# The order of 19 slots in a routed layer, and the last low half of p in two operations

## What was changed

The order of the slots becomes 14 plain, 4 mixed, 1 plain; before it was 1 mixed, 14 plain, 3 mixed, 1 plain. In each slot's products, the one that reads the low half of the folded weights becomes the third of each three, so that for the first slot only the sixth waits for the last unit's low half; the first slot's other products now wait for all 16 high halves and 15 low ones, where the first slot before waited for the four units of its two experts alone. The subtraction that makes the last tile of p_lo is cut into columns 0 to 255 and 256 to 2047; TensorE's wait ahead of the first two token tiles is met by the first cut, and it waits for the second ahead of the third token tile.

```diff
-        turns = [0] + list(range(NP, NSL - 1)) + list(range(1, NP)) + [NSL - 1]
+        turns = list(range(NP, NSL - 1)) + list(range(NP)) + [NSL - 1]
...
             act.wait_ge(ctxn_done, NS)
-            act.wait_ge(p_lo_ready, NS)
+            act.wait_ge(p_lo_ready, NS + 1)
...
             dve.wait_ge(p_hi_ready, NS)
-            nc.vector.tensor_tensor(p_lo[0:REST, NF, :], prob[0:REST, 0, :], p_hi[0:REST, NF, :],
-                                    ALU.subtract).then_inc(p_lo_ready, 1)
+            for cut in (slice(0, 2 * P), slice(2 * P, T)):
+                nc.vector.tensor_tensor(p_lo[0:REST, NF, cut], prob[0:REST, 0, cut], p_hi[0:REST, NF, cut],
+                                        ALU.subtract).then_inc(p_lo_ready, 1)
...
+            pe.wait_ge(p_lo_ready, NS + 1)
             attend(2, 0, range(7))
...
                 for k in range(KD):
-                    for part, other in ((0, fold_hi), (0, fold_lo), (1, fold_hi)):
+                    for part, other in ((0, fold_hi), (1, fold_hi), (0, fold_lo)):
+                        if n == 0 and m == 3 * KD - 1:
+                            pe.wait_ge(fold_lo_done, NU)
...
-            pe.wait_ge(fold_hi_done, 2 * KD)
-            pe.wait_ge(fold_lo_done, 2 * KD)
             for n in range(NSL):
-                if n == 1:
-                    pe.wait_ge(fold_hi_done, NU)
-                    pe.wait_ge(fold_lo_done, NU)
                 slot_bias(n)
                 if n + 2 < NSL:
                     slot_transposes(n + 2)
+                if n == 0:
+                    pe.wait_ge(fold_hi_done, NU)
+                    pe.wait_ge(fold_lo_done, NU - 1)
                 slot_products(n)
```

## The program it belongs to

```python
x = x + jnp.tanh(g_xattn[0]) * xattn(ctx_1024, layernorm(x))
x = x + jnp.tanh(g_ffn[0]) * ffn(layernorm(x), gate_w, gate_b, expert_w, expert_b, out_w, out_b)

def xattn(enc, dec):                       # softmax over the tokens, for each context row
    a = softmax(jnp.einsum('bed,btd->bet', enc, dec), axis=-1)
    return jnp.einsum('bet,bed->btd', a, enc)

def ffn(x, ...):
    idx = jnp.argmax(xt @ gate_w + gate_b, axis=-1)
    all_out = jnp.einsum('td,edh->teh', xt, expert_w) + expert_b[None]
    sel = the row of all_out that idx picks
    return sel @ out_w + out_b
```

## The kernel as it stood

| | |
|---|---|
| time, median of 3 runs | 219.65 us (219.64 to 219.75) |
| the profiled execution's own time | 219.72 us |
| its span in the profile | 218.0 us |
| mean granted clock of TensorE | 0.995 |
| PE busy | 201.4 us (92%) |
| DVE busy | 163.4 us (75%) |
| POOL busy | 153.3 us (70%) |
| ACT busy | 113.0 us (52%) |

### Its profile

How to read it: one execution, slowest core, us unless ns; L and a number is a source line. 1 busy time by engine, 2 the same in 40 slices (tenths; PEclk the granted TensorE clock), 3 DMA queues, 4 the chain that set the end, 5 groups by cost and what they waited for, 6 DMA issues and landing times.

```text
span 218.0 us, 5190 instructions
## 1 busy us (share of the span) xinstructions
PE 201.4 (92%) x1546; PEld 144.5 (66%) x1546; DVE 163.4 (75%) x523; ACT 113.0 (52%) x174; POOL 153.3 (70%) x200
## 2 busy tenths in 40 slices
PE   1999989999999999989999999999999999996980
PEld 1995434444443444778888979889999889685730
DVE  1699676989899998986887867677686895785860
ACT  2256595878778777855433334433344334653500
POOL 2357958989999866792969867888777820077773
PEclk9999999999999999999999999999999999999997
DMA  5999999991000050010024031331302313466321
GB/s 163 373 322 342 319 309 295 299 309 45 0 0 0 12 180 0 3 55 7 0 101 124 24 124 38 134 105 40 122 24 85 107 58 103 118 186 207 105 90 48
DMA packets 24700, 27.11 MB, mean 124 GB/s; under 512 B 2644, under 2 KB 23080, under 8 KB 24682
## 3 DMA queue, kind: packets, MB, share of 16 engines
q1 hardware_dynamic: 22730, 22.40, 34.7%
q0 software_dynamic: 1680, 4.22, 5.4%
q10 hardware_dynamic: 272, 0.26, 0.5%
HBM read 12.65 MB, written 13.76 MB: 121 GB/s over the span
## 4 chain that ended last, share of the span: by engine, by line
PE 57%; DVE 14%; POOL 8%; issue 6%; SPq 5%; DMA 4%; ACT 3%; POOLq 1%; DVEq 0%; ACTq 0%
PE ps L1044 21%; PE ps L1127 21%; PE ps L1068 4%; PE ps L1103 4%; SPq L344 3%; SPq L345 2%; DMA p_lo<-sorted_rows 2%; DVE smax L719 2%; PE ps L1262 2%; ACT prob L537 2%; DMA xr<-in_x_dram 2%; PE ps L1031 2%; POOL p_lo L397 2%; PE ps L1137 2%; POOL out_dram L493 1%
## 5 line engine op out<-in xcount | busy, mean ns | idle before, releaser
L1127 PE MATMUL ps<-cT_hi,p_hi 128*128 128x256 f16 x208 | 56.1, 272 | 0.8 <-DVE p_lo L761 0.8
L1127 PE MATMUL ps<-cT_hi,p_lo 128*128 128x256 f16 x194 | 52.8, 272 | 0.0
L1127 PE MATMUL ps<-cT_lo,p_hi 128*128 128x256 f16 x194 | 52.8, 272 | 0.0
L537 ACT ACTIVATE prob<-ps,nbias 128x2048 f32<-128x2048 f32 (+1 forms) x13 | 25.6, 1968 | 16.2 <-DVE nbias L722 12.7
L472 POOL TENSOR_SCALAR stage<-stage 128x512 f32<-128x512 f32 x16 | 23.9, 1495 | 13.9 <-ACT p_hi L557 7.9
L493 POOL DMA_INDIRECT out_dram<-p_lo x19 | 18.9, 993 | 19.9 <-DVE p_lo L962 14.7
L719 DVE TENSOR_REDUCE smax<-ps 128x2048 f32 (+2 forms) x12 | 27.5, 2291 | 5.2 <-PE ps L1044 5.1
L1044 PE MATMUL ps<-yT_hi,cT_hi 128*128 128x512 f16 (+1 forms) x104 | 28.7, 379 | 1.4 <-ACT prob L537 1.0
L1044 PE MATMUL ps<-yT_hi,cT_lo 128*128 128x512 f16 (+1 forms) x104 | 28.6, 379 | 0.0
L1044 PE MATMUL ps<-yT_lo,cT_hi 128*128 128x512 f16 (+1 forms) x104 | 28.6, 379 | 0.0
L540 ACT ACTIVATE p_hi<-prob 128x2048 f32 (+2 forms) x13 | 24.8, 1911 | 1.3
(11 more groups left out here) (180 smaller groups left out, 458.1 us busy)
## 6 DMA issues: line engine op xcount, KB each, us to landing
sorted_rows<-empty SPq DMA_DIRECT2D x4, 2201.5 KB, 21.7
stage<-in_L_ffn_expert_w_t_dram SPq DMA_DIRECT2D x8, 512.0 KB, 4.1
p_lo<-sorted_rows SPq DMA_DIRECT2D x19, 129.5 KB, 2.1
xr<-in_x_dram SPq DMA_DIRECT2D x3, 512.0 KB, 6.4
ctx<-in_ctx_dram SPq DMA_DIRECT2D x1, 1536.0 KB
stage<-in_ctx_t_dram SPq DMA_DIRECT2D x1, 768.0 KB, 8.8
stage<-in_ctx_t_dram SPq DMA_DIRECT2D x1, 577.0 KB, 9.7
xr<-in_x_dram SPq DMA_DIRECT2D x2, 256.0 KB, 4.1
```

The source lines that it names most:

```text
L537: nc.scalar.activation(prob[0:r, b, :], ps[0:r, 4 * b:4 * b + 4, :].rearrange("p a c -> p (a c)"), ACT.Exp, bias=nbias[0:r, bass.ds(j, 1)] ...
L1127: ins = nc.tensor.matmul(ps[:, C_BANKS[b], 0:D], left[0:right.shape[0], j, bass.ds(i * P, P)], right, start=j == 0 and m == 0, stop=j == N ...
```

## Timing with the edit

The edit saved 0.65% of the run time.

The changed kernel takes 218.31 us (median of 4 runs, 218.31 to 218.39) where the kernel before takes 219.69 us beside it (219.64 to 219.75): a ratio of 0.9935, 95% interval 0.9922 to 0.9947, or 1.38 us less. The profiled execution took 218.31 us, with a span of 216.6 us and a mean granted clock of 0.99.

What follows compares the result with a forecast made beforehand. TensorE feeds every later stage at 97 us, and GpSimd's 19 back-to-back stores set the end, so both gains add: 219.65 - 0.65 - 0.55 = 218.45. Predicted 218.5 us, 8 in 10 between 218.0 and 219.7.

Steps and rivals of the forecast that it cites:

- The step on the cut: Near 97 us: the first cut removes TensorE's 0.81 us wait; the chain through the residual gains about 0.65 us.
- The step on the first store: In the tail: a plain first slot needs one sum, so GpSimd's first store comes about 0.55 us earlier.
- the risk: In the tail: a load as late again, four mixed slots behind it; tail loses about 0.65 us, total near 219.6.

## Review

### Why the prediction held, and which of its terms were off

**The main cause.** The time fell by 1.38 us (219.69 to 218.31). The larger part is TensorE's wait for the last low half of p near 97 us: with the cut of that subtraction alone the kernel took 218.86 us, 0.86 us below the kernel before on the same chip. In TensorE's products the step that held this wait was 1.08 us long and is now 0.11 us. The rest, about 0.5 us (1.38 - 0.86), is what the slots add on top of the cut: a first slot with one sum in place of two, and products that need not wait for the last low half of the folded weights, so that the row of 19 back-to-back stores on GpSimd starts earlier.

**Both act on one chain, and at its start they add exactly.** The start of the first store, counted in one execution of each kernel from the start of the subtraction of p's last low half:

| kernel | first store after | against before |
|---|---|---|
| before | 95.72 us | |
| the cut alone | 94.78 us | -0.94 us |
| the slots alone (new order of slots and products, the subtraction in one operation) | 95.00 us | -0.72 us |
| the whole change, but the old order of the products | 94.50 us | -1.22 us |
| the whole change | 94.06 us | -1.66 us |

From there the account closes: of the 1.66 us, 0.16 us are lost among the stores, and this execution began the subtraction 0.08 us later (94.83 against 94.75 us), which leaves the 1.42 us by which the last store is earlier.

**The step on the cut was right, its size too small.** The prediction said that TensorE's wait of 0.81 us goes, but that VectorE's second cut would hold the residual until about 97.25 us and leave about 0.65 us (97.96 - 97.25 is 0.71). VectorE did hold it, and went on to it without idle time, but it was through sooner: the two cuts took 2.35 us against 2.28 us for one operation, and the residual started at 97.11 us. Counted from the start of the subtraction, the residual came 0.93 us earlier, and in the time the cut alone brought 0.86 us. The attention behind it kept TensorE busy, as the prediction said, so nothing took the gain up.

**The step on the first store was right, its size too small as well.** The prediction gave it 0.55 us, for one sum in place of two. The first store gained 0.72 us: 0.52 us for the second sum, 0.13 us because the mixed slot's first sum had also waited for its products of 512 columns (it began 0.47 us after the start of the VectorE operation ahead of it, the plain slot's 0.34 us after), and 0.07 us because a mixed slot's sum is longer itself (0.48 against 0.41 us). With the old order of the products, and so a wait for all 16 low halves, the first store is 0.44 us later by the count of the table; the plain slot in front alone brings 0.28 us of the 0.72 us, and the rest hangs on reading the last low half late. That kernel took 218.65 us, against 218.43 us for the whole change on the same chip, but the times of the two overlap.

**The loss at the end was left out of the sum.** The prediction took the stores as back to back to the end and kept a late load as the risk. The load was late again (ScalarE idle 1.39 us, VectorE 1.01 us), and two of the last stores waited 0.07 and 0.23 us beyond their normal gap. The reason is a reserve that runs out. A store can start about 0.8 us after its slot's sum has ended, and what a sum is earlier than that is the reserve. Plain slots build it up, since their sums come about 1.05 us apart and the stores 1.29 us; a late load takes some of it; and each mixed slot takes more: after the change their last sums ended 2.22, 1.73, 1.73 and 1.51 us after the sum ahead, so the four took 2.03 us of the reserve beyond what the stores' own steps give back. Five traced executions have four mixed slots behind the late load. They can be put in order by the end of the ninth slot's sum, counted from the first store, which tells roughly how much the late load had taken:

| kernel | ninth sum ends | idle time between the last stores beyond the normal gap |
|---|---|---|
| the change, but the old order of the products | 8.05 us | none |
| the slots alone, 219.12 us | 8.68 us | none |
| the whole change, 218.20 us | 8.83 us | 0.27 us |
| the whole change, 218.31 us | 9.02 us | 0.30 us |
| the slots alone, 219.61 us | 9.29 us | 0.55 us |

So a late load alone need not cost anything; how late it is decides. And with one of the four mixed slots moved to the seventh place the ninth sum ended at 9.08 us, about as late as after the change, but the idle time was gone and the last store 0.29 us earlier. It takes both, the late load and the mixed slots behind it. (That kernel took 218.12 us, with times within the range of the changed kernel's.) The risk was named; the prediction had it as all or nothing, 0.65 us lost or none, where 0.30 us were, 0.16 us more than the kernel before lost among its stores.

That the total came out within 0.2 us of the forecast is in part luck: both gains were put too small, by 0.2 us or more and by 0.17 us, and the loss was left out, so the errors are of opposite sign.

**What the slots bring depends on the execution.** Without the cut, the new order gave times from 219.12 to 221.88 us, with medians 0.06 and 0.11 us below the kernel before's. In the profile at 219.61 us ScalarE idled 1.75 us for a load, and the last stores stood idle for 0.55 us; in the one at 219.12 us it idled 1.14 us, and the stores did not wait. The changed kernel, run again, took 218.00 to 218.89 us, with a median of 218.43 us.

**What stays open.** By the medians of that chip the cut brings 0.86 us, the slots alone 0.06 to 0.11 us, and both 1.34 us; the 0.4 us between lie within what late loads add from one execution to the next, but no run shows why they add less with the cut. Nor was it tried why a load that can land in 2 us takes up to 4.9 us here. In all eight traces, the loads issued ahead of the first store landed in 1.9 to 2.3 us, and every wait of an engine for a late load comes after the stores have begun. The Trainium skill, in "DMA: Bandwidth & Descriptors", section "SWDGE vs HWDGE vs iDMA", says that inside each DMA engine the DMAs of GpSimd and those of the other issuers stand in different queues, which the engine serves in turn. That would let the stores delay the loads; the traces fit it, and no run here tests it.

### What to carry to other kernels

Where an engine at the end does one step per item at a fixed pace (here a store each 1.29 us), its end is its first start plus the steps as long as every item is there in time, so shorten what stands ahead of the first item, and give it the item that is ready with the fewest operations. But look at the reserve as well: items that come slower than that pace (here mixed slots, 1.5 us and more each) should not all stand at the end, behind a load that may be late. And where a consumer begins with a small part of a producer's output, cutting the producer there costs little (0.07 us here) and takes the consumer's wait away.

### What the runs showed of the hardware

- An indirect store of 128 rows keeps GpSimd busy for 0.98 us, and where the rows are ready the next starts 1.29 us after it began, in every trace here (in two traces one store took 1.11 us). The Trainium skill, in "DMA: Bandwidth & Descriptors", section "Anatomy of one DMA — SWDGE (gpsimd) path", lists the descriptor generation as "small, variable" within a fixed cost of about 2 us for a DMA. Whether the 0.98 us are that work no run here shows; if they are, they are not small, and for the tail it is the measured 1.29 us that counts.
- From the end of the first slot's sum to the start of its store pass 0.82 us (187.66 + 0.41 to 188.89 us), and no store in the eight traces follows its sum by less than 0.79 us.
- Loads of 129.5 KB land in 1.9 to 2.3 us when they are issued before the first store. Those issued after it have a median of 2.4 to 3.3 us, by the trace, and a worst of 2.9 to 4.9 us, which differs between two executions of the same kernel (4.2 and 3.4 us for the changed one).
